# Loading the expert weights from SyncE and the token tiles from GpSimd in a mixture-of-experts phase

## The chip, the cores and the metric

The kernel runs on one core of a Trainium2 chip. The metric is device time in microseconds; the kernel before took 1849.86 us, the median of 3 runs (1849.61 to 1853.22). The engines are TensorE (PE, with its weight loads shown apart as PEld), VectorE (DVE), ScalarE (ACT), GpSimd (POOL) and SyncE (SP). SP, ACT and POOL can each issue DMAs; a "q" behind an engine's name in a row (SPq, ACTq) stands for its instruction sequencer, which issues them.

## The reference, cut to what matters

The input x has 4 x 1024 tokens of width 256. A state-space block comes first, and then a mixture of 8 experts, 2 of which are used for each token:

```
x = x + layernorm(attn(layernorm(x)))
h = layernorm(x)
logits = h @ gate_w
top_v, top_i = top_k(logits, 2);  top_p = softmax(top_v)
g = h @ Wg[e];  u = h @ Wu[e]                # 256 x 704 for each expert e
d = (silu(g) * u) @ Wd[e]                    # 704 x 256
expert_out = sum over the token's two experts of top_p * d
shared = silu(h @ Sg) * (h @ Su) @ Sd
x = x + layernorm(expert_out + shared)
```

Everything is float32. The change touches only how the operands of `g`, `u` and `d` get into SBUF.

## The kernel before, in words

`phase1` (to about 1,190 us of the span) computes the state-space block, the shared expert and the routing. It leaves four things in DRAM: the rows after the first residual (`x1_d`), the shared expert's result (`sh_d`, "sum_scratch" in the profile), and the normalised rows sorted by expert (`xs_d`, "expert_in_scratch"), each with its token number and its two gates appended. In SBUF it leaves the tables `te` and `tab`, which say for each tile of 128 sorted rows which expert it belongs to and at which row of `xs_d` it starts.

`phase2` walks over NT = 71 such tiles. Tiles of one expert lie next to each other, eight or nine of them on average. Each engine has its own instruction stream, in the order in which it is written, and they meet on semaphores:

- TensorE, in iteration t: `pe_gate(t)` (8 matmuls into bG, L1120), `pe_turn_h(t-1)` (6 transposes, L1144), `pe_up(t)` (8 matmuls into bU, L1120), `pe_turn_in(t+1)` (2 transposes of the next input tile, L1152), `pe_down(t-1)` (12 matmul instructions into bD, L1163). `pe_gate` waits until its expert's four weight DMAs have landed (`s_wt`), `pe_turn_in` until its input tile has (`s_in`).
- ScalarE, in iteration t: silu of bG (L1298), the copy of bHA to `hT` (L1304), the copy of bX to `xtT` (L1309). In front of them it also loads the weights: expert 0 at once, and at the head of iteration t = -1 to 5 it waits until expert t+1 has landed and issues the four DMAs of expert t+2 (L1223 to L1227). One expert is 704 + 704 + 704 KB.
- VectorE computes the gate (L1175), copies bHB, multiplies silu by bU, and scales bD by the gate into `yt` (L1346).
- GpSimd adds `yt` to the token's rows of `sum_scratch` with an indirect DMA that accumulates (L1259, "the scatter" below), one for each tile, and never two in flight: it waits for the landing of the one before (`s_ys`).
- SyncE loads the input tiles `xt` (132 KB each, L1239). There are NX = 4 buffers, so it runs up to four tiles ahead, held back only until the scatter of the tile four before has landed. The row number comes from `tab` through a register (`value_load`, L1238). From tile 35 on it also loads the eight pieces `x1s` (512 KB each), which are wanted after the last tile. After the last tile it reloads the sums, and stores the output.

Of the kernel before, what the change touches and what calls it, by code (L numbers as in the profile page):

```python
# [7 lines left out]
U32 = mybir.dt.uint32  # L8
ALU = mybir.AluOpType
# [3 lines left out]
P = 128  # L13
DM = 256
# [3 lines left out]
E = 8  # L18
TOPK = 2
FI = 704  # L20
# [5 lines left out]
KD = DM // P  # L26
# [3 lines left out]
NT = NTOK * TOPK // P + E - 1  # L30
RW = DM + 8
TOK, P1, P2, I1 = DM, DM + 1, DM + 2, DM + 3
SPARE = E * CAP
# [36 lines left out]
def build(nc, x, norm_w, in_proj_w, conv_w, dt_w, dt_b, A_log, B_w, C_w, D_skip, out_proj_w,  # L70
          gate_w, Wg, Wu, Wd, Sg, Su, Sd, out):
    x_rows = x.rearrange("b t d -> (b t) d")
    out_rows = out.rearrange("b t d -> (b t) d")

    x1_d = nc.dram_tensor("x1_scratch", (NTOK, DM), F32).ap()
    sh_d = nc.dram_tensor("sum_scratch", (NTOK + P, DM), F32).ap()
    xs_d = nc.dram_tensor("expert_in_scratch", (SPARE + E * P, RW), F32).ap()
    b_d = nc.dram_tensor("b_scratch", (NCH * NS, CH), F32).ap()

    with ExitStack() as top:  # L80
        def sem(name):
            return top.enter_context(nc.semaphore(name))

        def sbp(name, shape, dt=F32):
            return top.enter_context(nc.sbuf_tensor(name, shape, dt))

        ident = sbp("ident", [P, P])
        base = sbp("base", [P, E])
        padi = sbp("padi", [P, E], U32)
        iota_e = sbp("iota_e", [P, E])  # L90
        te = sbp("te", [P, NT + 1])
        tab = sbp("tab", [1, 2, NT + 1], I32)

        phase1(nc, sem, x_rows, norm_w, in_proj_w, conv_w, dt_w, dt_b, A_log, B_w, C_w, D_skip,
               out_proj_w, gate_w, Sg, Su, Sd, b_d, x1_d, sh_d, xs_d, ident, base, padi, iota_e, te, tab)
        phase2(nc, sem, Wg, Wu, Wd, x1_d, sh_d, xs_d, out_rows, ident, te, tab)
# [969 lines left out]
def phase2(nc, sem, Wg, Wu, Wd, x1_d, sh_d, xs_d, out_rows, ident, te, tab):  # L1066
    with ExitStack() as ctx:
        def sb(name, shape, dt=F32):
            return ctx.enter_context(nc.sbuf_tensor(name, shape, dt))
# [4 lines left out]
        NF = len(FIT)  # L1074
        NB4 = 4
        NX = 4
        UT = 4
        NU = NTOK // P // UT
        w_g = sb("w_g", [P, E * KD * FI])
        w_u = sb("w_u", [P, E * KD * FI])  # L1080
        w_d = sb("w_d", [P, E * NF * DM])
        xt = sb("xt", [P, NX, RW])
# [4 lines left out]
        yt = sb("yt", [P, 2, DM])  # L1087
        gt = sb("gt", [P, 2])
        x1s = sb("x1s", [P, NU, UT, DM])
# [4 lines left out]
        s_wt = sem("s_wt")  # L1094
        s_in = [sem(f"s_in{i}") for i in range(NX)]
        s_tx = sem("s_tx"); s_kx = sem("s_kx"); s_g = sem("s_g"); s_gu = sem("s_gu"); s_si = sem("s_si"); s_h = sem("s_h")
# [11 lines left out]
        s_x1u = sem("s_x1u"); s_acc = [sem(f"s_acc{u}") for u in range(NU)]; s_out = sem("s_out")  # L1108
# [72 lines left out]
        def unit_rows(d, u):  # L1181
            return d[u * UT * P:(u + 1) * UT * P, :].rearrange("(j p) d -> p j d", p=P)
# [21 lines left out]
        def pool_stats(e, u):  # L1204
            e.wait_ge(s_st, 2 * u + 2)
            e.tensor_scalar(va[:, u, :], mv[:, u, :, 1], 1.0, EPS_LN, ALU.mult, ALU.add).then_inc(s_va, 1)  # L1206
            newton(e, s_rr, s_nn, s_nm, u, mv[:, u], va[:, u], rr[:, u], tn, nm[:, u])

        def act_root(e, u):
            e.wait_ge(s_va, u + 1)  # L1210
            e.activation(rr[:, u, :], va[:, u, :], ACT.Ln).then_inc(s_rl, 1)
            e.wait_ge(s_rl, u + 1)
            e.activation(rr[:, u, :], rr[:, u, :], ACT.Exp, scale=-0.5).then_inc(s_rr, 1)

        def act_norm(e, u):
            e.wait_ge(s_nm, u + 1)
            for q in range(UT):
                e.activation(acc[:, u, q, :], acc[:, u, q, :], ACT.Identity, scale=rr[:, u, q:q + 1], bias=nm[:, u, q:q + 1]).then_inc(s_no3, 1)

        def weights(e, x_):  # L1220
            n = NF - 1
            o = x_ * KD * FI
            e.dma_start(w_g[:, o:o + KD * FI].rearrange("p (k n) -> p k n", k=KD), Wg[x_].rearrange("(k p) n -> p k n", p=P)).then_inc(s_wt, 16)  # L1223
            e.dma_start(w_u[:, o:o + KD * FI].rearrange("p (k n) -> p k n", k=KD), Wu[x_].rearrange("(k p) n -> p k n", p=P)).then_inc(s_wt, 16)  # L1224
            o = x_ * NF * DM
            e.dma_start(w_d[:, o:o + n * DM].rearrange("p (k n) -> p k n", k=n), Wd[x_][0:n * P, :].rearrange("(k p) n -> p k n", p=P)).then_inc(s_wt, 16)  # L1226
            e.dma_start(w_d[0:FI - n * P, o + n * DM:o + NF * DM], Wd[x_][n * P:FI, :]).then_inc(s_wt, 16)  # L1227

        block = ctx.enter_context(nc.Block())

        @block.sync
        def _(e):
            for t in range(NT):
                if t >= NX:
                    e.wait_ge(s_tx, t + 1 - NX)
                    e.wait_ge(s_gt, t + 1 - NX)
                    e.wait_ge(s_ys, 16 * (t + 1 - NX))
                row = e.value_load(tab[0:1, 1, t:t + 1], min_val=0, max_val=SPARE + (E - 1) * P)  # L1238
                e.dma_start(xt[:, t % NX, :], xs_d[bass.ds(row, P), :]).then_inc(s_in[t % NX], 16)  # L1239
                if t >= NT // 2 and t - NT // 2 < NU:  # L1240
                    u = t - NT // 2
                    e.dma_start(x1s[:, u, :, :], unit_rows(x1_d, u)).then_inc(s_x1u, 16)
            e.wait_ge(s_dn, NT)
            e.wait_ge(s_ys, 16 * NT)
            for u in range(NU):
                e.dma_start(acc[:, u, :, :], unit_rows(sh_d, u)).then_inc(s_acc[u], 16)
            for u in range(NU):
                e.wait_ge(s_o, UT // 2 * (u + 1))
                e.dma_start(unit_rows(out_rows, u), x1s[:, u, :, :]).then_inc(s_out, 16)
            e.wait_ge(s_out, 16 * NU)  # L1250

        @block.gpsimd
        def _(e):
            for t in range(NT):
                e.wait_ge(s_in[t % NX], 16 * (t // NX + 1))
                e.wait_ge(s_yt, t + 1)
                if t:
                    e.wait_ge(s_ys, 16 * t)
                e.indirect_dma_start(out=sh_d, out_offset=bass.IndirectOffsetOnAxis(ap=xt[:].bitcast(U32)[:, t % NX, TOK:TOK + 1], axis=0),  # L1259
                                     in_=yt[:, t % 2, :], in_offset=None, compute_op=ALU.add).then_inc(s_ys, 16)  # L1260
            for u in range(NU):
                pool_stats(e, u)

# [21 lines left out]

        @block.scalar
        def _(e):
            weights(e, 0)
            for t in range(-1, NT + 1):
                if t + 2 < E:  # L1290
                    e.wait_ge(s_wt, 64 * (t + 2))
                    weights(e, t + 2)
                if 0 <= t < NT:
                    e.wait_ge(s_g, t + 1)
                    if t >= 2:
                        e.wait_ge(s_h, t - 1)
                    for f in range(2):
                        i = e.activation(sgm[:, t % 2, f * FH:(f + 1) * FH], bG[f][:, 0:FH], ACT.Silu)  # L1298
                    i.then_inc(s_si, 1)
                if t >= 1:  # L1300
                    e.wait_ge(s_th, t)
                    if t >= 3:
                        e.wait_ge(s_dn, t - 2)
                    e.copy(hT[:, (t - 1) % 2, 0:NB4, :].rearrange("p k q -> p (k q)"), bHA[:]).then_inc(s_ka, 1)  # L1304
                if t + 1 < NT:
                    e.wait_ge(s_tx, t + 2)
                    if t + 1 >= 2:
                        e.wait_ge(s_gu, t)
                    e.copy(xtT[:, (t + 1) % 2, :, :].rearrange("p k q -> p (k q)"), bX[:, 0:KD * P]).then_inc(s_kx, 1)  # L1309
            e.preload_act_table_set(LOGEXP)  # L1310
            for u in range(NU + 1):
                if u < NU:
                    act_root(e, u)
                if u:
                    act_norm(e, u - 1)
# [59 lines left out]
```

## Time and profile before

| quantity | value |
|---|---|
| median of 3 runs | 1849.86 us |
| profiled execution, its own time | 1849.61 us |
| its span | 1847.9 us |
| mean granted TensorE clock | 0.95 of full |
| start of `phase2`'s first weight DMA | 1196.3 us |
| last tile's down matmuls end | about 1806 us |
| TensorE busy, 1300 to 1795 us | every slice full |

The profiled execution's own time is 1.7 us above its span and 0.25 us below the median. The page divides the span into 40 slices of 46.2 us; `phase2` begins near the end of slice 26. Rows of a timeline have the start, the time taken, engine, line, operation and operands, and in brackets how long the engine had been idle before and what ended that.

### The profile page before, as it was taken

What the parts mean: (1) busy time and instruction counts of PE and PEld (TensorE: products, weight loads), DVE (VectorE), ACT (ScalarE), POOL (GpSimd) and SP (SyncE); (2) the same over time, 40 slices, a digit from 0 to 9 for tenths busy, and PEclk for the clock granted to TensorE, in tenths of its full rate; (3) what the DMA queues carried; (4) which work ended last, traced back from release to release, by engine and by line L of the source; (5) the groups of instructions that cost most, each with busy time, mean ns of one, the idle gap of its engine ahead of it and who ended that gap; (6) DMA issues with size and microseconds to landing.
All of it is one profiled execution on the core that took longest, in us unless ns stands there. A gap on an engine that the chain in (4) does not pass through costs nothing. (4 is left out here: it accounts for less than half of the span.)

```text
span 1847.9 us, 23292 instructions
## 1 busy us (share of the span) xinstructions
PE 1595.0 (86%) x6828; PEld 1031.9 (56%) x6828; DVE 1170.2 (63%) x1953; ACT 857.9 (46%) x1498; POOL 993.6 (54%) x1121
## 2 busy tenths in 40 slices
PE   5788898898998998998998775379999999999990
PEld 2344555555644645645555444256777777777770
DVE  1399999898999898998989993212222222222225
ACT  3566657567567577576675562111212212122124
POOL 0578678778778788788788872301211212212114
PEclk9899999999999999999999887689999999999996
DMA  3111112111211111111112101284212233122116
GB/s 94 47 40 47 46 42 83 64 58 40 70 58 45 60 59 48 63 58 53 56 43 81 45 30 47 85 267 135 32 33 33 34 78 80 33 35 33 32 30 188
DMA packets 89801, 115.67 MB, mean 63 GB/s; under 512 B 10992, under 2 KB 66000, under 8 KB 89680
## 3 DMA queue, kind: packets, MB, share of 16 engines
q1 hardware_dynamic: 61536, 73.63, 13.3%
q0 software_dynamic: 13680, 19.05, 5.9%
q10 hardware_dynamic: 14464, 21.50, 3.4%
q8 instruction: 61, 1.00, 0.2%
q14 instruction: 60, 0.49, 0.1%
HBM read 81.05 MB, written 33.10 MB: 62 GB/s over the span
## 5 line engine op out<-in xcount | busy, mean ns | idle before, releaser
L894 POOL TENSOR_TENSOR bb<-u,br 128x512 f32<-128x512 f32 x512 | 645.1, 1272 | 181.8 <-DVE hh L749 179.7
L615 ACT ACTIVATE bA<-dt,a_neg 128x512 f32<-128x512 f32 x512 | 353.4, 692 | 293.1 <-DVE hh L749 287.8
L480 PEld LDWEIGHTS bH<-ident,hh 128*128 128x128 f32 x2048 | 254.3, 146 | 297.4 <-issue 153.3
L480 PE MATMUL bH<-ident,hh 128*128 128x128 f32 x2048 | 324.3, 284 | 70.4 <-DVE hh L749 56.3
L1259 POOL DMA_INDIRECT sum_scratch<-yt,xt x71 | 110.3, 1554 | 510.6 <-DVE yt L1346 493.6
L749 DVE TENSOR_TENSOR_SCAN hh<-bA,bb 128x512 f32<-128x512 f32 x256 | 306.5, 1210 | 45.6 <-ACT bA L615 35.5
L749 DVE TENSOR_TENSOR_SCAN hh<-bA,hl,bb 128x512 f32<-128x512 f32 x256 | 322.5, 1271 | 17.7 <-ACT bA L615 17.7
L766 DVE SCALAR_TENSOR_TENSOR yT<-bH,bc,yT 128x512 f32<-128x512 f32 x360 | 262.8, 730 | 32.6 <-PE bH L480 32.1
L1298 ACT ACTIVATE sgm<-bG 128x352 f32<-128x352 f32 x142 | 58.1, 461 | 336.6 <-PE bG L1120 300.3
L1163 PE MATMUL bD<-w_d,hT 128*128 x852 | 197.7, 382 | 5.1 <-ACT hT L1304 5.1
L1120 PE MATMUL bG<-w_g,xtT 128*128 x568 | 183.5, 467 | 8.5 <-ACT xtT L1309 8.5
L1120 PE MATMUL bU<-w_u,xtT 128*128 x568 | 179.8, 459 | 0.0
L1163 PEld LDWEIGHTS bD<-w_d,hT 128*128 128x128 f32 x852 | 157.6, 192 | 25.1 <-issue 6.1
L1339 DVE TENSOR_TENSOR hm<-sgm,bU 128x352 f32<-128x352 f32 x142 | 67.6, 518 | 154.8 <-issue 126.4
L1120 PEld LDWEIGHTS bG<-w_g,xtT 128*128 128x128 f32 x568 | 109.4, 193 | 59.2 <-issue 11.4
L491 PE MATMUL bY<-hs,ident 128*128 128x512 f32 x256 | 138.1, 622 | 0.0
L380 PE MATMUL A<-xc,w_dt 128*128 128x512 f32 x256 | 129.5, 596 | 6.4 <-ACT dt L546 6.4
L1120 PEld LDWEIGHTS bU<-w_u,xtT 128*128 128x128 f32 x568 | 102.5, 190 | 45.4 <-issue 0.2
L361 PE MATMUL A<-xin,w_tap 128*128 128x512 f32 x256 | 124.5, 595 | 0.0
L1331 DVE COPY hT<-bHB 128x128 f32<-128x128 f32 (+1 forms) x142 | 34.1, 282 | 139.2 <-PE bHB L1144 139.2
L1346 DVE TENSOR_SCALAR yt<-bD,gt 128x256 f32<-128x256 f32 x71 | 34.3, 484 | 133.0 <-PE bD L1163 133.0
L634 ACT ACTIVATE hs<-bH,bc 128x512 f32<-128x512 f32 x128 | 87.8, 686 | 52.2 <-PE bH L480 49.8
(175 smaller groups left out, 1871.1 us busy)
## 6 DMA issues: line engine op xcount, KB each, us to landing
br<-b_scratch SPq DMA_DIRECT2D x128, 256.0 KB, 3.2
xt<-expert_in_scratch SPq DMA_DIRECT2D x71, 132.0 KB, 2.1
w_g<-in_L_ffn_Wg_dram ACTq DMA_DIRECT2D x8, 704.0 KB, 4.3
w_u<-in_L_ffn_Wu_dram ACTq DMA_DIRECT2D x8, 704.0 KB, 6.0
w_d<-in_L_ffn_Wd_dram ACTq DMA_DIRECT2D x8, 640.0 KB, 7.5
xp<-in_L_attn_x_dram SPq DMA_DIRECT2D x8, 512.0 KB, 4.9
xr<-in_L_attn_x_dram SPq DMA_DIRECT2D x8, 512.0 KB, 5.0
x_scratch<-xr SPq DMA_DIRECT2D x8, 512.0 KB, 3.2
```

The costliest lines, as they stand in the source:

```text
L361: i = e.matmul(at(b, c)[:], w_tap[:, d, q, :], xin[:, d, q:q + CH], start=(q == 0), stop=(q == TAPS - 1))
L380: i = e.matmul(at(b, c)[:], w_dt[:, q, m * P:(m + 1) * P], xcs[:, q, :], start=(q == 0), stop=(q == ND - 1))
L480: i = e.transpose(bH[g % NH][:, q * P:(q + 1) * P], hh[:, (n - 1) % 2, q, d * P:(d + 1) * P], ident[:])
L491: e.matmul(bY[:], ident[:], hs[:, q % 2, :], start=(q % NS == 0), stop=(q % NS == NS - 1)).then_inc(s_ya, 1)
L615: e.activation(bA[g % NA][:], dt[c % 2][:, d, :], ACT.Exp, scale=a_neg[:, d, n:n + 1]).then_inc(s_a, 1)
L634: e.activation(hs[:, q % 2, :], bH[(c * SLOTS + k) % NH][:], ACT.Identity, scale=bc[cs % 2][:, 0, NS + q % NS:NS + q % NS + 1]).then_inc(s ...
L749: e.tensor_tensor_scan(hh[:, n % 2, d, :], bA[g % NA][:], bb[:, k % NB, :], hl[:, n, d:d + 1] if c % 2 else 0.0, ALU.mult, ALU.add).then_i ...
L766: e.scalar_tensor_tensor(out=yy[:, d, :], in0=bH[g % NH][:], scalar=cm, in1=yy[:, d, :], op0=ALU.mult, op1=ALU.add).then_inc(s_y, 1)
L894: e.tensor_tensor(bb[:, k % NB, :], u[c % 2][:, d, :], br[:, n % NR, :], ALU.mult).then_inc(s_bb, 1)
L1120: i = e.matmul(banks[f][:, 0:FH], xtT[:, t % 2, k, :], w[:, bass.ds(ex * (KD * FI) + (k * FI + f * FH), FH)], start=(k == 0), stop=(k == K ...
L1163: i = e.matmul(bD[:, 0:DM], hT[:, t % 2, q, :], w_d[:, bass.ds(ex * (NF * DM) + q * DM, DM)], start=(q == 0), stop=(q == NF - 1))
L1259: e.indirect_dma_start(out=sh_d, out_offset=bass.IndirectOffsetOnAxis(ap=xt[:].bitcast(U32)[:, t % NX, TOK:TOK + 1], axis=0), in_=yt[:, t ...
```

## The change

The `weights` function goes away. SyncE now issues all weights: the four DMAs of an expert, then a wait until all four have landed, then the next expert; right behind the last it issues the eight `x1s` loads, without a wait between them. ScalarE issues nothing any more and waits for no weights. GpSimd gets the loads of the input tiles: its stream becomes load 0, load 1, load 2, scatter 0, load 3, scatter 1, and so on, in which load t+1 stands in front of scatter t-1. Each load keeps its waits and its `value_load`.

```
         @block.sync
         def _(e):
-            for t in range(NT):
-                if t >= NX:
-                    e.wait_ge(s_tx, t + 1 - NX)
-                    e.wait_ge(s_gt, t + 1 - NX)
-                    e.wait_ge(s_ys, 16 * (t + 1 - NX))
-                row = e.value_load(tab[0:1, 1, t:t + 1], min_val=0, max_val=SPARE + (E - 1) * P)
-                e.dma_start(xt[:, t % NX, :], xs_d[bass.ds(row, P), :]).then_inc(s_in[t % NX], 16)
-                if t >= NT // 2 and t - NT // 2 < NU:
-                    u = t - NT // 2
-                    e.dma_start(x1s[:, u, :, :], unit_rows(x1_d, u)).then_inc(s_x1u, 16)
+            n = NF - 1
+            for x_ in range(E):
+                (the four dma_start of the old weights(e, x_), unchanged)
+                e.wait_ge(s_wt, 64 * (x_ + 1))
+            for u in range(NU):
+                e.dma_start(x1s[:, u, :, :], unit_rows(x1_d, u)).then_inc(s_x1u, 16)
             e.wait_ge(s_dn, NT)
...
         @block.gpsimd
         def _(e):
-            for t in range(NT):
-                e.wait_ge(s_in[t % NX], 16 * (t // NX + 1))
-                e.wait_ge(s_yt, t + 1)
-                if t:
-                    e.wait_ge(s_ys, 16 * t)
-                e.indirect_dma_start(out=sh_d, ... tile t ..., compute_op=ALU.add).then_inc(s_ys, 16)
+            for t in range(-1, NT + 1):
+                if t + 1 < NT:
+                    if t + 1 >= NX:
+                        e.wait_ge(s_tx, t + 2 - NX)
+                        e.wait_ge(s_gt, t + 2 - NX)
+                        e.wait_ge(s_ys, 16 * (t + 2 - NX))
+                    row = e.value_load(tab[0:1, 1, t + 1:t + 2], min_val=0, max_val=SPARE + (E - 1) * P)
+                    e.dma_start(xt[:, (t + 1) % NX, :], xs_d[bass.ds(row, P), :]).then_inc(s_in[(t + 1) % NX], 16)
+                if t >= 1:
+                    e.wait_ge(s_in[(t - 1) % NX], 16 * ((t - 1) // NX + 1))
+                    e.wait_ge(s_yt, t)
+                    if t >= 2:
+                        e.wait_ge(s_ys, 16 * (t - 1))
+                    e.indirect_dma_start(out=sh_d, ... tile t - 1 ..., compute_op=ALU.add).then_inc(s_ys, 16)
...
         @block.scalar
         def _(e):
-            weights(e, 0)
             for t in range(-1, NT + 1):
-                if t + 2 < E:
-                    e.wait_ge(s_wt, 64 * (t + 2))
-                    weights(e, t + 2)
```

## Rows read from the trace of the kernel before

**Rows 1.** The page's slices: TensorE's busy tenths and the DMA engines'.

```profile
PE   5788898898998998998998775379999999999990
DMA  3111112111211111111112101284212233122116
```

**Rows 2.** The page's part 4: the chain that ended last, by line.

```profile
PE bD L1163 9%; PE bU L1120 8%; PE bG L1120 8%; DMA w_d<-in_L_ffn_Wd_dram 3%; PE bHA L1144 2%; PE bHB L1144 1%; PE bX L1152 1%; DMA sum_scratch<-yt,xt 0%; POOL rr L109 0%; ACTq L1226 0%; ACTq L1224 0%; DMA w_g<-sum_scratch 0%; POOL va L1206 0%; ACTq L1223 0%; POOL nm L102 0%
```

**Rows 3.** Timeline of the first two tiles, 1196 to 1220 us.

```profile
1196.26 0.41 ACTq L1223 DMA_DIRECT2D w_g<-in_L_ffn_Wg_dram  x1
...
1206.41 0.37 ACTq L1223 DMA_DIRECT2D w_g<-in_L_ffn_Wg_dram  x1
...
1208.74 0.37 ACT L1309 COPY xtT<-bX 128x256 f32<-128x256 f32 x1 [34.16 <-issue]
...
1209.26 4.77 PE L1120 MATMUL bG<-w_g,xtT 128*128 x8 [5.62 <-ACT xtT L1309]
...
1216.98 1.28 ACT L1298 ACT_TABLE_LOAD   x1 [7.87 <-issue]
...
1219.50 4.17 PE L1120 MATMUL bG<-w_g,xtT 128*128 x8 [2.89 <-ACT xtT L1309]
```

**Rows 4.** Timeline, the last iteration held up by weights.

```profile
1264.73 4.54 PE L1163 MATMUL bD<-w_d,hT 128*128 x12 [2.00 <-ACT hT L1304]
...
1269.10 2.53 PE L1120 MATMUL bG<-w_g,xtT 128*128 x8
```

**Rows 5.** Windows of 10 us: busy by engine, TensorE's clock, DMA share, GB/s.

```profile
1250.00:1260.00 10.00, 8.50 (x39) 6.17 (x38) 2.35 (x7) 1.57 (x4) 1.54 (x1) 1.00 0.78 243
1260.00:1270.00 10.00, 8.00 (x28) 5.74 (x27) 2.02 (x6) 1.57 (x4) 0.00 (x0) 0.83 0.82 245
1270.00:1280.00 10.00, 10.00 (x45) 7.32 (x44) 2.68 (x9) 1.80 (x5) 2.82 (x2) 1.00 0.17 27
```

**Rows 6.** Timeline of one steady tile, 1400 to 1409 us.

```profile
1400.53 0.48 DVE L1346 TENSOR_SCALAR yt<-bD,gt 128x256 f32<-128x256 f32 x1 [1.80 <-PE bD L1163]
...
1401.75 1.55 POOL L1259 DMA_INDIRECT sum_scratch<-yt,xt  x1 [6.65 <-DVE yt L1346]
...
1405.43 0.15 PEld L1152 LDWEIGHTS bX<-ident,xt 128*128 128x128 f32 x1
...
1408.73 0.48 DVE L1346 TENSOR_SCALAR yt<-bD,gt 128x256 f32<-128x256 f32 x1 [1.80 <-PE bD L1163]
```

**Rows 7.** Two scatters back to back on GpSimd in phase 1: the second's row.

```profile
1179.87 0.96 POOL L979 DMA_INDIRECT expert_in_scratch<-zro,padi  x1 [0.30 <-issue]
```

**Rows 8.** SyncE's lines 1238 and 1239: ns least/median/most, first and last start.

```profile
L1238 SPq TENSOR_LOAD <-tab x71: 262/267/473, 1196.3 to 1782.8; - x71
L1239 SPq DMA_DIRECT2D xt<-expert_in_scratch x71: 337/338/373, 1197.3 to 1783.5; - x71
```

**Rows 9.** Line 1239, SyncE's loads from 1300 us on.

```profile
DMA to landing us min/median/max: 1.9/2.1/3.4
```

**Rows 10.** Line 979, GpSimd's eight plain scatters of phase 1.

```profile
DMA to landing us min/median/max: 2.4/2.4/2.4
```

**Rows 11.** Tile sum_scratch, GpSimd's 61 accumulating scatters, 1300 to 1800 us.

```profile
DMA to landing us min/median/max: 3.5/3.8/4.2
```

**Rows 12.** Windows of the steady tile, columns as in rows 5.

```profile
1403.50:1404.00 0.50, 0.50 (x4) 0.29 (x3) 0.45 (x2) 0.50 (x2) 0.00 (x0) 1.00 0.54 29
...
1405.00:1405.10 0.10, 0.10 (x1) 0.03 (x1) 0.00 (x0) 0.00 (x0) 0.00 (x0) 1.00 0.24 31
...
1407.20:1407.30 0.10, 0.10 (x2) 0.07 (x2) 0.00 (x0) 0.00 (x0) 0.00 (x0) 1.00 0.03 11
...
1408.00:1408.10 0.10, 0.10 (x2) 0.08 (x1) 0.00 (x0) 0.00 (x0) 0.00 (x0) 1.00 0.06 21
```

**Rows 13.** Line 1239, the one load issued at 1253 us, amid weights.

```profile
DMA to landing us min/median/max: 6.2/6.2/6.2
```

**Rows 14.** Line 1259, the one scatter issued at 1231.0 us, amid weights.

```profile
DMA to landing us min/median/max: 7.6/7.6/7.6
```

More of the change, by code:

```diff
@@ L1218, in act_norm @@
                 e.activation(acc[:, u, q, :], acc[:, u, q, :], ACT.Identity, scale=rr[:, u, q:q + 1], bias=nm[:, u, q:q + 1]).then_inc(s_no3, 1)
[L1220 to L1227, printed above, removed]
         block = ctx.enter_context(nc.Block())
@@ L1232, in _ @@
         def _(e):
-            for t in range(NT):
-                if t >= NX:
-                    e.wait_ge(s_tx, t + 1 - NX)
-                    e.wait_ge(s_gt, t + 1 - NX)
-                    e.wait_ge(s_ys, 16 * (t + 1 - NX))
-                row = e.value_load(tab[0:1, 1, t:t + 1], min_val=0, max_val=SPARE + (E - 1) * P)
-                e.dma_start(xt[:, t % NX, :], xs_d[bass.ds(row, P), :]).then_inc(s_in[t % NX], 16)
-                if t >= NT // 2 and t - NT // 2 < NU:
-                    u = t - NT // 2
-                    e.dma_start(x1s[:, u, :, :], unit_rows(x1_d, u)).then_inc(s_x1u, 16)
+            n = NF - 1
+            for x_ in range(E):
+                o = x_ * KD * FI
+                e.dma_start(w_g[:, o:o + KD * FI].rearrange("p (k n) -> p k n", k=KD), Wg[x_].rearrange("(k p) n -> p k n", p=P)).then_inc(s_wt, 16)
+                e.dma_start(w_u[:, o:o + KD * FI].rearrange("p (k n) -> p k n", k=KD), Wu[x_].rearrange("(k p) n -> p k n", p=P)).then_inc(s_wt, 16)
+                o = x_ * NF * DM
+                e.dma_start(w_d[:, o:o + n * DM].rearrange("p (k n) -> p k n", k=n), Wd[x_][0:n * P, :].rearrange("(k p) n -> p k n", p=P)).then_inc(s_wt, 16)
+                e.dma_start(w_d[0:FI - n * P, o + n * DM:o + NF * DM], Wd[x_][n * P:FI, :]).then_inc(s_wt, 16)
+                e.wait_ge(s_wt, 64 * (x_ + 1))
+            for u in range(NU):
+                e.dma_start(x1s[:, u, :, :], unit_rows(x1_d, u)).then_inc(s_x1u, 16)
             e.wait_ge(s_dn, NT)
@@ L1253, in _ @@
         def _(e):
-            for t in range(NT):
-                e.wait_ge(s_in[t % NX], 16 * (t // NX + 1))
-                e.wait_ge(s_yt, t + 1)
-                if t:
-                    e.wait_ge(s_ys, 16 * t)
-                e.indirect_dma_start(out=sh_d, out_offset=bass.IndirectOffsetOnAxis(ap=xt[:].bitcast(U32)[:, t % NX, TOK:TOK + 1], axis=0),
-                                     in_=yt[:, t % 2, :], in_offset=None, compute_op=ALU.add).then_inc(s_ys, 16)
+            for t in range(-1, NT + 1):
[11 more added lines that the diff above has]
+                        e.wait_ge(s_ys, 16 * (t - 1))
+                    e.indirect_dma_start(out=sh_d, out_offset=bass.IndirectOffsetOnAxis(ap=xt[:].bitcast(U32)[:, (t - 1) % NX, TOK:TOK + 1], axis=0),
+                                         in_=yt[:, (t - 1) % 2, :], in_offset=None, compute_op=ALU.add).then_inc(s_ys, 16)
             for u in range(NU):
```

## The prediction

> **What bounds the kernel now.** I read the page's slices first. `phase2` begins in slice 26; from there TensorE's row is full to the last slice, and the DMA engines' row is high for two slices and then falls to 1 to 3 [rows 1]. So there are two stages: a short one in which weights stream in, and a long one in which TensorE alone is the limit. The chain that ended last says the same: nearly all of it in this phase is matmuls, and 3% of the span hangs on weight DMAs [rows 2]. The reader is to see that only the first stage has something to win, and to look in the second for anything that the change could put in front of TensorE.
>
> **First stage, what it removes.** The weights of expert 0 are issued from 1196.26, and ScalarE comes out of its wait for them at 1206.41; only after issuing the next expert does it copy `xtT`, at 1208.74, and the first gate matmuls start at 1209.26. Silu of tile 0 then stands behind the wait for expert 1, so its table load starts at 1216.98 and gate 1 at 1219.50 [rows 3]. The later waits cost less each, up to 2.00 us in front of the down matmuls at 1264.73, and gate 6 starts at 1269.10 [rows 4]. From then on a tile takes 8.20 us (`yt` at 1400.53, the next at 1408.73) [rows 6].
>
> With the waits gone from ScalarE, gate 0 can start as soon as the weights of expert 0 are there: 1206.4 and about 0.4 us of release, so 1206.8. Its matmuls take 4.77 us at the low clock, as now, to 1211.6. The table load (1.28) and silu lie beside the up matmuls, eight of the same shape as gate 6's 2.53 [rows 4], to 1214.1; the turn and the copy of the next tile follow, and gate 1 starts at about 1214.9. Then 8.2 us a tile: gate 2 at 1223.1, gate 6 at 1255.9. Against 1269.10 that is **13.2 us won**. If gate 1 is as slow as now (4.17 for 2.53) it is 11.5. The weights of experts 1 to 7 are not missed: a tile of expert 1 comes eight or nine tiles in, about 70 us after the first, and the last expert's weights are in near 1270 as now, since the pace (wait, then four DMAs) is the same.
>
> The move of the weights to SyncE costs nothing by itself: behind its waits stand only `x1s`, wanted after the last tile.
>
> **Second stage, what it adds.** The input tiles move from a queue that was up to four tiles ahead to GpSimd's, where the order is scatter t-2, load t+1, scatter t-1. Load t+1 stands behind scatter t-2, and scatter t-2 waits for `yt` of that tile, which comes with the end of TensorE's iteration t-1. TensorE wants the tile in `pe_turn_in(t+1)`, in iteration t. So from load 3 on, 68 loads are in a loop: down matmuls, `yt`, scatter, load, turn, down matmuls. Its parts are in one steady tile [rows 6]: from `yt` (1400.53) to the scatter's start (1401.75) 1.22; the scatter on GpSimd 1.55; then 0.30 between two DMAs on GpSimd [rows 7]; the load, L; from the turn's weight load (1405.43) to the next `yt` (1408.73) 3.30. The period is 6.37 + L. **The loop is hidden only if L is at most 8.20 - 6.37 = 1.83 us**; what L has above it is a stall on each tile.
>
> The trace has no plain load issued by GpSimd, so L is bounded. From below: the same load on SyncE takes 2.1 from issue to landing (1.9 at least) [rows 9]: a stall of 0.27. GpSimd's plain scatters of the same 132 KB take 2.4 [rows 10]: 0.57. But both stand in a queue that is free. Here the load follows an accumulating scatter on the same queue: issued at 1401.75, its packets run from about 1403.5 to 1405.05 [rows 12], and it lands 3.8 after issue, at 1405.55 [rows 11]. If packets of one queue go in order, the load's can't begin before 1405.05. SyncE's load has packets from 1407.2 to 1408.05, 0.85 us [rows 12]; with 0.4 from last packet to landing (as the scatter's 1405.1 to 1405.55) the load lands at 1406.25 to 1406.3. It would have been issued at 1401.75 + 1.55 + 0.30 = 1403.60, so L is 2.65, and the stall 0.8. From above: reading the row number takes 0.7 us on SyncE (1782.8 to 1783.5, first 1196.3 to 1197.3) [rows 8]. I count it at nothing, as GpSimd's sequencer can do it during the scatter's 1.55; without that cover the load starts 0.7 later, at 1404.3, and with 2.4 lands at 1406.7: a stall of 1.3. I take 0.8, since it comes from the row of what stands directly in front, and keep 0.27 and 1.35 as ends.
>
> The Trainium skill has a price for such a DMA (DMA: Bandwidth & Descriptors, Anatomy of one DMA — SWDGE (gpsimd) path): about 2.0 us fixed and bytes over 436e3. For 135,168 bytes this gives, as an estimate, 2.31 us, a stall of 0.48, and by it a total near 1891 us; no load of this kind is in the trace of before, and its 2.4 for a scatter of that size agrees with it nearly.
>
> **The same loop while weights stream.** Before, tiles were fetched early enough not to feel the weights. Loads 3 and after now sit in the loop during that stage: a load issued amid weights took 6.2 us [rows 13], a scatter 7.6 instead of 3.8 [rows 14]. With L = 6 the period is 12.4, a stall of 4.2. After an idle stretch of 2.00 us the down matmuls took 4.54 at a clock of 0.83 in that window (in part at 1.2 GHz) [rows 4, 5], against some 2.75 (the 3.30 above less about 0.5 for the turn), while the window with 1.5 us idle kept 1.00 [rows 5]. So each such tile costs another 1.8, together 6.0. How long: from gate 2 (1223) until the weights are in (1270, where the DMA share falls to 0.17 [rows 5]) and `x1s` behind them, 8 x 512 KB at 245 GB/s [rows 5], 17 us, to 1287. That is 64 us, at 14.2 a tile 4 tiles: **24 us lost**. Least, if loads fall in the gaps between experts: 8.
>
> **The sum**, against the profiled execution's 1849.61 (its span is 1847.9; the median is 0.25 above): -13.2 + 24 + (68 - 4) x 0.8 = 51.2, so +62.0: **1911.6 us**, and the same 1912 against the median. The tail after the last tile does not change: SyncE is free by then, and the reload waits for the last scatter as before.
>
> **The rivals.**
>
> - *The load does not queue behind the scatter* (packets mix, or the ring is free sooner): L 2.1 to 2.4, stall 0.27 to 0.57, 17 to 36 us, with the rest of the sum 1878 to 1897; say 1888. For it: the free-queue rows. Against it: the scatter's packets hold 0.54 of the engines' time at 1403.5 and still 0.24 after 1405.0 [rows 12]. The skill's price comes out here.
> - *Faster: the load is hidden.* It needs L under 1.83 in the steady stage and gaps between the weight batches to hit in the first. GpSimd's descriptor work for a plain load would have to be short and its packets go between the scatter's. Then -13.2 and 0 to 8 back: 1836 to 1844, say 1840. It decides at L = 1.83; SyncE's least in the steady stage is 1.9, which speaks against it. Even at no steady stall the 24 us of the first stage would make it slower.
> - *The load waits longer*: the row number isn't read under the scatter, or the queue holds the load until the scatter has landed (1405.55, and 1.2 more: 1406.75). Both give about 1.35 a tile, 86 us, in all 1947.
> - *The stall passes 2 us*: both of these together, and the clock falls every tile as after 1262. (2.0 + 1.8) x 64 = 243 us: about 2100.
> - *The change does nothing*: weights hidden and tiles too. The 13 us in the timeline are plain, so little speaks for it.
>
> **How the numbers follow.** Likeliest, a stall of 0.8: chance 0.46, 1912. No queueing, 1888: 0.25. Longer wait, 1947: 0.15. Clock lost, 2100: 0.04. Hidden load, 1840: 0.08. Nothing: 0.02. Less than 0.2% either way (3.7 us) is about what a measurement of this kernel can't tell from no change. The range reaches from 1860 (below the no-queue case, where the first stage costs less than 24) to 1960 (above the longer wait), and leaves out the hidden load, the lost clock and the ends of the others. Faster 0.08, same 0.03, slower 0.89.
>
> **What would show it.** Right: in the steady stage a tile takes about 9.0 us instead of 8.20; TensorE's idle time stands in front of bX (L1152), ended by the DMA of `xt`; the load starts on GpSimd within 0.4 us of the scatter's end and lands 2.6 after; gate 0 starts near 1206.8 and gate 1 near 1215; between 1225 and 1287 some four tiles take 12 to 14 us; ScalarE has no weight waits. Wrong, step by step: L from GpSimd under 1.83, or a load whose packets run beside the scatter's (then 1840 or 1888); a gap of a microsecond between scatter and load (then 1947); a clock below 1.00 in the steady stage. A wait of another engine behind the late tile that I have not seen, such as VectorE's gate (L1175), which also needs it and stands ahead of the copies of bHB, would lengthen the period beyond 6.37 + L.

## The result and the profile after

The changed kernel takes 1900.96 us in the median of 4 runs (1899.01 to 1904.16) against 1850.09 (now 4 runs too): slower by 2.73%, ratio 1.0273 with a 95% interval of 1.0252 to 1.0293. The forecast was 1912 us, slower, in a range of 1860 to 1960. Its profiled execution took 1905.28 us with a span of 1903.7, so it is 4.3 us above its own median; the differences below are taken between spans, 55.8 us.

The slices, and part 4 of the page, the chain by line:

```profile
PE   5788898998998998988987765579999999999991
PEclk9899999999999999999999796799999999999996
DMA xt<-expert_in_scratch 13%; PE bD L1163 10%; DVE yt L1342 2%; PE bX L1152 2%; POOLq L1252 1%; DVE gt L1175 1%; POOL sum_scratch L1259 1%; DVE gt L1177 1%; PE bG L1120 0%; DMA w_d<-in_L_ffn_Wd_dram 0%; DMA sum_scratch<-yt,xt 0%; PE bU L1120 0%; POOL rr L109 0%; POOLq L1253 0%; DMA w_g<-sum_scratch 0%
```

TensorE's tenths look as full as before [rows 1]; a stall of 8% does not show in tenths. The chain shows it. Before, it ran through all of TensorE's groups, and 3% of it through `w_d` [rows 2]. Now it runs through only two of them, bX and bD, and the gate and up matmuls have nearly left it: in their place stands the landing of `xt`, 13% of the span.

The first tiles, timeline from 1196 us (the lines that answer to [rows 3, 4]):

```profile
1196.85 0.37 SPq L1227 DMA_DIRECT2D w_g<-in_L_ffn_Wg_dram  x1
...
1205.64 1.28 ACT L1294 ACT_TABLE_LOAD   x1
...
1206.90 4.51 PE L1120 MATMUL bG<-w_g,xtT 128*128 x8 [1.69 <-DMA w_d<-in_L_ffn_Wd_dram]
...
1214.55 2.63 PE L1120 MATMUL bG<-w_g,xtT 128*128 x8 [0.55 <-ACT xtT L1305]
...
1222.85 2.53 PE L1120 MATMUL bG<-w_g,xtT 128*128 x8
...
1232.38 0.69 PE L1152 MATMUL bX<-ident,xt 128*128 128x128 f32 x2 [3.97 <-DMA xt<-expert_in_scratch]
...
1232.86 5.32 PE L1163 MATMUL bD<-w_d,hT 128*128 x12
...
1246.21 0.44 PE L1152 MATMUL bX<-ident,xt 128*128 128x128 f32 x2 [2.64 <-DMA xt<-expert_in_scratch]
...
1246.48 2.78 PE L1163 MATMUL bD<-w_d,hT 128*128 x12
...
1258.50 0.69 PE L1152 MATMUL bX<-ident,xt 128*128 128x128 f32 x2 [3.85 <-DMA xt<-expert_in_scratch]
...
1258.98 4.22 PE L1163 MATMUL bD<-w_d,hT 128*128 x12
...
1281.65 0.44 PE L1152 MATMUL bX<-ident,xt 128*128 128x128 f32 x2 [4.20 <-DMA xt<-expert_in_scratch]
...
1281.92 4.47 PE L1163 MATMUL bD<-w_d,hT 128*128 x12
```

Gates 0, 1 and 2 start at 1206.90, 1214.55 and 1222.85: the gain is there. From 1223 on the turn of the next tile (bX) waits for its landing, up to 4.20 us beyond the matmuls before it. Behind the three waits of 3.85 to 4.20 us the down matmuls (L1163) take 4.22 to 5.32 instead of 2.78; behind the one of 2.64 they don't.

One steady tile (answers to [rows 6]):

```profile
1455.60 0.48 DVE L1342 TENSOR_SCALAR yt<-bD,gt 128x256 f32<-128x256 f32 x1 [2.43 <-PE bD L1163]
...
1456.86 1.60 POOL L1259 DMA_INDIRECT sum_scratch<-yt,xt  x1 [6.61 <-DVE gt L1177]
...
1457.93 1.13 POOL L1253 DMA_DIRECT2D xt<-expert_in_scratch  x1
...
1461.50 0.20 PEld L1152 LDWEIGHTS bX<-ident,xt 128*128 128x128 f32 x2 [1.11 <-DMA xt<-expert_in_scratch]
...
1464.60 0.48 DVE L1342 TENSOR_SCALAR yt<-bD,gt 128x256 f32<-128x256 f32 x1 [2.60 <-PE bD L1163]
```

From `yt` to `yt` it is 9.00 us here, 8.91 in the median of the 54 tiles between 1300 and 1780 us, 8.95 in their mean; before it was 8.20 in each. The load starts 1.07 after the scatter. GpSimd's rows of 1310 to 1780 us give the load's own time in ns and its landing in us (least/median/most):

```profile
L1253 POOL DMA_DIRECT2D xt<-expert_in_scratch x52: 838/1136/1159, 1315.6 to 1771.9; - x52
...
DMA to landing us min/median/max: 3.2/3.4/3.6
```

On SyncE's queue the median was 2.1 us [rows 9]. Windows of the same tile (answers to [rows 12], same columns):

```profile
1458.30:1458.80 0.50, 0.50 (x5) 0.40 (x4) 0.18 (x1) 0.50 (x3) 0.50 (x2) 1.00 0.00 0
1458.80:1459.30 0.50, 0.50 (x3) 0.30 (x2) 0.30 (x2) 0.46 (x1) 0.26 (x1) 1.00 0.98 37
1459.30:1459.80 0.50, 0.50 (x3) 0.38 (x2) 0.00 (x0) 0.00 (x0) 0.00 (x0) 1.00 0.70 94
1459.80:1460.30 0.50, 0.50 (x3) 0.29 (x2) 0.00 (x0) 0.00 (x0) 0.00 (x0) 1.00 1.05 190
1460.30:1460.80 0.50, 0.50 (x3) 0.09 (x1) 0.00 (x0) 0.00 (x0) 0.00 (x0) 1.00 0.62 186
```

The DMA engines, quiet until 1458.8, are then busy with scatter and load back to back for some 2.1 us, where before the scatter's packets and the load's stood 2 us apart. TensorE is busy through all of these windows and runs out of work after 1460.8.

The sizes of the packets tell which transfer they belong to: the scatter's have 1 KB, the load's, on GpSimd, 4.2 KB (4224 bytes, four rows each). The DMA view of 1459.0 to 1459.9 us, and of 1460.4 to 1461.2:

```profile
DMA packets 82, 0.08 MB, mean 92 GB/s; under 512 B 1, under 2 KB 82, under 8 KB 82
...
DMA packets 33, 0.07 MB, mean 90 GB/s; under 512 B 16, under 2 KB 16, under 8 KB 33
```

In the first stretch not one packet is above 2 KB, so none is the load's. In the second nothing of 1 KB is left: 17 packets are the load's, and the other 16 are shorter than 512 bytes. Only in the half microsecond between them do both kinds occur (15 of the load's 32). So the load's packets follow the scatter's, as the prediction supposed.

The account, from these starts:

| part | forecast | measured |
|---|---|---|
| start, gate 6 if each tile took 8.20 after gate 2: 1222.85 + 32.8 = 1255.65 against 1269.10 | -13.2 | -13.4 |
| first stage, `yt` of tile 0 at 1223.05 to `yt` of tile 5 at 1286.43, less 5 x 8.20 | +24 | +22.4 |
| the other 65 steps from `yt` to `yt`, 575.5 us against 529.0 | +51.2 | +46.6 |
| sum | +62.0 | +55.6 |

That is the difference of the spans, 55.8, to 0.2 us.

### The profile page after: what moved, and what is told of

Same layout as the page of the kernel before. It is cut to its first block and busy times, and to the rows that moved or that the text cites. A ratio compares the mean times of both kernels' runs of the same rounds, so it can differ in the third digit from the quotient of the medians.

```text
span 1903.7 us, 23292 instructions
## 1 busy us (share of the span) xinstructions
PE 1613.4 (85%) x6828; PEld 1030.7 (54%) x6828; DVE 1170.3 (61%) x1953; ACT 858.3 (45%) x1498; POOL 1039.9 (55%) x1192
## 3 DMA queue, kind: packets, MB, share of 16 engines
q10 hardware_dynamic: 4224, 4.19, 0.7%
## 5 line engine op out<-in xcount | busy, mean ns | idle before, releaser
L1163 PE MATMUL bD<-w_d,hT 128*128 x852 | 203.2, 390 | 0.8 <-ACT hT L1300 0.8
L1163 PEld LDWEIGHTS bD<-w_d,hT 128*128 128x128 f32 x852 | 160.3, 195 | 21.0 <-issue 1.0
L1305 ACT COPY xtT<-bX 128x256 f32<-128x256 f32 x71 | 26.4, 372 | 227.7 <-PE bX L1152 227.7
```

Source lines behind the costliest of these rows:

```text
L1163: i = e.matmul(bD[:, 0:DM], hT[:, t % 2, q, :], w_d[:, bass.ds(ex * (NF * DM) + q * DM, DM)], start=(q == 0), stop=(q == NF - 1))
```

## The experiments

The ratio is to runs of the kernel before on the same chip, with its 95% interval. Texts in parentheses inside a code block stand for code left out.

**1. The weights' half alone.** Both kinds of load on SyncE; ScalarE issues nothing, as in the changed kernel, and GpSimd has only the scatters, as before:

```
@block.sync
+            weights(e, 0)
             for t in range(NT):
                 (waits, value_load and tile load as before)
+                if NX <= t < NX + E - 1:
+                    e.wait_ge(s_wt, 64 * (t + 1 - NX))
+                    weights(e, t + 1 - NX)
```

> The half of the change that takes the weights off ScalarE, alone: both kinds of load on SyncE, one expert's weights behind each of the tile loads 4 to 10, scatters alone on GpSimd. My theory (the weights' waits on ScalarE cost 13 us, the tile loads on GpSimd cost the rest): 8.20 us a tile from the first tiles on, gate 6 near 1256, total 1836 to 1838. Rival (the 13 us are lost to something else, such as transfers that crowd each other): 1846 to 1850, with stalls between 1230 and 1290.

Measured: 1838.80 us, ratio 0.9940 (0.9923 to 0.9957), 0.8 us above the expected range and, with experiments 9 and 10, the fastest here. Windows of its trace, the stage with weights and the one without:

```profile
1230.00:1290.00 60.00, 59.57 (x263) 44.16 (x262) 17.39 (x51) 12.06 (x29) 10.87 (x7) 1.00 0.82 250
1290.00:1790.00 500.00, 499.63 (x2192) 371.44 (x2191) 142.64 (x426) 101.56 (x243) 94.78 (x61) 1.00 0.24 46
```

With the DMA engines at 0.82 for 60 us TensorE is idle for 0.4 of them. So crowded transfers cost nothing by themselves where a tile is loaded well ahead. The gain forecast is real. Of its 13.2 us the spans show 9.9: two tiles took 8.87 and 8.82, 1.3 us together, because their loads, held on SyncE behind the last weights, had lost most of their lead and landed 6.7 and 5.9 us after issue; and the first `yt` came at 1225.19 instead of 1223.05, 2.1 us later than in the changed kernel (experiment 9).

**2. The tiles' half alone.** Weights on ScalarE as before, tile loads and scatters on GpSimd as in the changed kernel, on SyncE only `x1s`:

```
@block.sync
-            (tile loads)
             for u in range(NU):
+                e.wait_ge(s_dn, NT // 2 + u)
                 e.dma_start(x1s[:, u, :, :], unit_rows(x1_d, u)).then_inc(s_x1u, 16)
```

> The other half alone: tile loads on GpSimd in the order of the changed kernel, weights on ScalarE as before; x1s stay on SyncE, from tile 35 on. My theory: the steady tile takes 8.9 us as in the changed kernel, 0.7 x 64 = 45 us, and the first stage pays both ScalarE's waits and slow tile loads, so 1905 to 1920. Rival (the steady stall comes from the weights' move, not the tiles'): near 1850.

Measured: 1903.38 us, ratio 1.0293 (1.0272 to 1.0313). Tiles of 1300 to 1780 us take 8.91 in the median, exactly as with the whole change. Its waits of 1300 to 1800 us, engine and line waited for, us in total, times, longest:

```profile
PEld bX L1152 <- DMA xt<-expert_in_scratch: 58.1, 55, 2.2
PE bX L1152 <- DMA xt<-expert_in_scratch: 27.3, 55, 1.6
```

The two rows overlap in time; the second is what the matmuls lose, 0.50 us a tile. The other 0.2 of the stall is the turn's weight load, which now starts with its matmuls and not under the ones before. The steady stall belongs to the tiles' move alone. The total came 2 us under the expected range: the first stage paid less. ScalarE's waits and the slow tile loads overlap in it, and `x1s` no longer falls in it; which of the two saved how much is not shown.

**3. The same queue, one place earlier.**

```
-            for t in range(-1, NT + 1):
-                if t + 1 < NT:
+            for t in range(-2, NT + 1):
+                if t + 2 < NT:
...
(waits, value_load and load of tile t + 2; scatter of tile t - 1 behind it as it was)
```

> The changed kernel, with each tile load one place earlier in GpSimd's stream (load t+2 ahead of scatter t-1 instead of load t+1). Still GpSimd's queue, still the same number of DMAs. Theory (the loop down, yt, scatter, load, turn sets the period): the load has a whole tile more, the period goes back to 8.20, total 1837 to 1845, the upper end if the first stage still stalls a little. Rival (GpSimd's queue or its descriptor work is the limit in itself, by throughput): the tile stays at 8.9 us, total near 1900.

Measured: 1848.28 us over 10 runs, ratio 0.9994 (0.9982 to 1.0005). Each tile from 1300 us on takes 8.20 again, with as many DMAs on GpSimd as in the changed kernel. So it is the loop that cost 46.6 us, not the queue's throughput. The total missed the expected range (1837 to 1845) by 3 us, all in the first stage, where seven tiles took 8.2 to 12.5 (67.7 us where 57.4 would do). GpSimd's row for its loads of 1300 to 1780 us:

```profile
L1253 POOL DMA_DIRECT2D xt<-expert_in_scratch x58: 562/570/582, 1306.5 to 1774.0; - x58
...
DMA to landing us min/median/max: 2.2/2.4/3.7
```

**4. The row number read earlier.**

```
+            row = row_of(0)
             for t in range(-1, NT + 1):
                 (waits)
-                    row = e.value_load(tab[0:1, 1, t + 1:t + 2], ...)
                     e.dma_start(xt[:, (t + 1) % NX, :], ...)
+                    if t + 2 < NT:
+                        row = row_of(t + 2)
                 (scatter t - 1; row_of is the value_load as it was)
```

> The changed kernel, with the register load of the next row number ahead of the scatter instead of between scatter and load, which takes 0.66 us of GpSimd's sequencer out of the way. Theory A (the load's landing is set by its packets waiting for the scatter's on the same DMA queue, as I predicted): the load starts 0.6 earlier but lands at nearly the same time after the scatter's start (4.4 us), tile still 8.8 to 8.9, total 1893 to 1901. Theory B (the sequencer's time between scatter and load sets it): landing 0.66 earlier, stall 0.7 down to 0.1, total 1858 to 1866.

Measured: 1901.22 us, ratio 1.0275 (1.0255 to 1.0294); tile 8.89. One scatter and its load:

```profile
1462.55 1.60 POOL L1263 DMA_INDIRECT sum_scratch<-yt,xt  x1 [6.64 <-DVE gt L1177]
1463.60 1.16 POOL L1255 DMA_DIRECT2D xt<-expert_in_scratch  x1
```

The time is theory A's (0.2 us above its range), but one part of it fell: the load did not start earlier. It starts 1.05 after the scatter with or without the register read in between (1.07). The read costs nothing, as forecast, yet this run alone can't tell whether packets or GpSimd's own work set the landing.

**5. A shorter scatter.**

```
-    in_=yt[:, (t - 1) % 2, :], in_offset=None, compute_op=ALU.add).then_inc(s_ys, 16)
+    in_=yt[:, (t - 1) % 2, :], in_offset=None).then_inc(s_ys, 16)
```

> The changed kernel, with a scatter that overwrites instead of adding, so that the sum over a token's two experts and the shared expert is left out. Phase 1's plain scatters of the same size take 0.96 us on GpSimd and land in 2.4, against 1.60 and 3.9. Theory (the load is late because the scatter in front of it on the same queue takes long): the load lands about 3.1 to 3.4 us after the scatter's start instead of 4.5, the steady tile goes back to 8.20, total about 1855 (first stage still slow). Rival (the load is slow on GpSimd by itself, 3.4 to 3.6 us from its start): the steady tile stays near 8.9.

Measured: 1852.79 us, ratio 1.0015 (1.0005 to 1.0025). Tile 8.20 in the median. The load's rows:

```profile
L1253 POOL DMA_DIRECT2D xt<-expert_in_scratch x57: 552/552/554, 1315.2 to 1776.8; - x57
...
DMA to landing us min/median/max: 2.3/2.4/2.5
```

Same order, same queue, and the load starts 1.07 after the scatter as in the changed kernel. It lands 3.4 after the scatter's start instead of 4.5, and the stall is gone. The load is not slow on GpSimd; it is slow behind an accumulating scatter.

**6. Half the bytes, the same number of rows.**

```
-    e.indirect_dma_start(out=sh_d, ...
-                         in_=yt[:, (t - 1) % 2, :], ...
+    e.indirect_dma_start(out=sh_d.rearrange("n (h d) -> (n h) d", h=2), ...
+                         in_=yt[:, (t - 1) % 2, 0:DM // 2], ...
```

> The changed kernel, with a scatter that adds only the first 128 of 256 columns, at another place of the same scratch, so that half of the experts' sum is left out: the same number of rows and descriptors, half the bytes. The row read ahead changed nothing, as the load's start stayed 1.05 us after the scatter's; so what is left is either the descriptors or the packets. Theory A (packets of the scatter hold the DMA engines): packets of 512 bytes take less, the load lands 0.3 to 0.7 earlier, tile 8.2 to 8.6. Theory B (the making of the descriptors on GpSimd, 1.60 and 1.13 us overlapped, sets it): landing and tile unchanged at 8.9.

Measured: 1880.52 us in the median of 2 runs, ratio 1.0169 (1.0150 to 1.0188); tile 8.52 in the median.

```profile
L1253 POOL DMA_DIRECT2D xt<-expert_in_scratch x55: 836/1137/1162, 1315.1 to 1777.8; - x55
...
DMA to landing us min/median/max: 2.7/3.0/3.2
```

GpSimd's own times are those of the changed kernel (1137 against 1136 ns for the load, 1.60 us for the scatter), and still the load lands 0.4 earlier and the stall is 0.32 instead of 0.71. So theory A holds for at least half of the stall: the scatter's packets are in the load's way. For the rest, packets that remain and descriptors are not separated by a run. An estimate: alone on GpSimd a load lands 1.8 us after the end of its own row (2.4 less 0.57, experiment 3). Behind the scatter its row ends 1.07 + 1.14 = 2.2 after the scatter's start, so with no packets in its way it would land at about 4.0. It does land at 4.5, and 3.8 would be hidden. About 0.5 of the 0.71 would then be packets, and 0.2 the longer row. (For experiment 5 the same working gives 1.07 + 0.55 + 1.8 = 3.4, as measured.)

**7. x1s late.**

```
             for u in range(NU):
+                e.wait_ge(s_dn, NT // 2 + u)
                 e.dma_start(x1s[:, u, :, :], unit_rows(x1_d, u)).then_inc(s_x1u, 16)
```

> The changed kernel, with the eight x1s loads held back until after the down matmuls of tiles 35 to 42. In the changed kernel the tile that met all eight took 14.33 us instead of 8.9. Theory (a tile load that meets a burst lands late): that tile goes to 8.9, and single 512 KB loads later cost up to 0.5 each, total 1896 to 1899. Rival (x1s cost nothing, the slow tile is the weights' doing): 1901.

Measured: 1898.20 us, ratio 1.0251 (1.0234 to 1.0269). In the trace the fifth tile is 8.89 instead of 14.33, but the fourth is 10.92 instead of 8.86. The interval overlaps that of the changed kernel, so the time agrees with the theory but does not prove it; experiment 10 gives better evidence.

**8. Weights spread out.** As 7, and before each expert but the first:

```
             for x_ in range(E):
+                if x_:
+                    e.wait_ge(s_dn, 5 * x_)
```

> The changed kernel with x1s late, and the weights of expert x issued after the down matmuls of tile 5x-1, so that they are spread over the first 36 tiles. Theory (each tile load that meets a batch of weights lands 3 to 4 us late and the clock falls behind it; the batch is issued by the same event as the scatter and the load): each of the 7 batches costs one tile of 14 to 15 us instead of 8.9, 35 to 42 us in all, against 19 in the changed kernel before x1s: total 1910 to 1920. Rival (the crowding of batches on each other is what costs): spread out they are free, total near 1878.

Measured: 1922.71 us, ratio 1.0400 (1.0384 to 1.0415), above the expected 1910 to 1920; the profiled execution was the fastest of the four, 1916.69 us, and what follows is its trace. In the stage with weights just seven tiles stand out, every fifth: 12.29, 14.78, 13.55, 14.49, 13.46, 12.04 and 11.95 us, 30 us above 7 x 8.91, where 35 to 42 were expected. One of them:

```profile
1308.14 0.37 SPq L1229 DMA_DIRECT2D w_g<-in_L_ffn_Wg_dram  x1
...
1310.44 1.13 POOL L1256 DMA_DIRECT2D xt<-expert_in_scratch  x1
...
1317.31 0.69 PE L1152 MATMUL bX<-ident,xt 128*128 128x128 f32 x2 [3.85 <-DMA xt<-expert_in_scratch]
...
1317.79 5.05 PE L1163 MATMUL bD<-w_d,hT 128*128 x12
```

A load issued 2.3 us into a batch lands 6.8 after its issue instead of 3.4, and the down matmuls behind the wait run at a granted clock of 0.54 (mostly the 1.2 GHz level). The rival is refuted: spread out, the batches are not free but cost more (experiment 7, with the same `x1s`, took 1898.20). Each batch here is released by the end of the down matmuls, and so, 2.3 us later, is the load that it delays. In the changed kernel the whole burst met five tiles, one of which, in a gap, took only 8.86; here each of the 7 batches met one.

**9. Expert 0 on ScalarE.** Experiment 1 with this edit:

```
@block.sync
-            weights(e, 0)
@block.scalar
+            weights(e, 0)
             for t in range(-1, NT + 1):
```

> The kernel of the first experiment, with the weights of expert 0 issued by ScalarE at its start, as before, and no wait; experts 1 to 7 stay on SyncE behind tile loads 4 to 10. In the first experiment gate 0 started at 1208.1, as the tile loads stood behind four weight DMAs; here the two go out side by side, as in the changed kernel, whose gate 0 started at 1206.9 and gate 1 at 1214.5. Theory: 1 to 2 us less than the first experiment, 1836 to 1838. Rival (the start is bound by the transfers, not by who issues them): same as the first experiment.

Measured: 1840.96 us, ratio 0.9957 (0.9944 to 0.9969), not the 1836 to 1838 of the theory. The rival holds: the interval overlaps that of experiment 1. From its first weight DMA to gate 0:

```profile
1198.54 0.42 ACTq L1223 DMA_DIRECT2D w_g<-in_L_ffn_Wg_dram  x1
...
1208.75 5.06 PE L1120 MATMUL bG<-w_g,xtT 128*128 x8 [2.62 <-DMA w_d<-in_L_ffn_Wd_dram]
```

10.21 us; it was 10.05 in the changed kernel and 10.35 in experiment 1. Next to nothing is won by another issuer; `phase1` merely ended at slightly different times in these traces (first weight DMA 1196.85 to 1198.54).

**10. Experiments 3 and 7 together.**

> The kernel of the third experiment (each tile load one place earlier on GpSimd) with x1s held back until after tile 35. There seven tiles after the second took 8.2 to 12.5, 10 us more than at 8.20 each, and the 12.5 was the one that met x1s. Theory (what is left of the loss are loads that meet bursts, for longer than the added tile of slack): the 12.5 goes to 8.2 or 9, total 1844 to 1845. Rival (it is the weights' own batches alone): 1848.

Measured: 1840.30 us, ratio 0.9951 (0.9939 to 0.9964), 4 us below the expected range. The interval lies clear of experiment 3's (0.9982 to 1.0005), so holding `x1s` back is worth some 8 us. The 12.5 is gone, and three tiles of 9.26, 9.85 and 9.71 are all that is above 8.20. But the second step, far ahead of `x1s`, was 9.98 in experiment 3 and is 8.20 here, so one trace of each does not tell which tiles owe their time to `x1s`. With the loads on GpSimd nearly the whole gain of the weights' move is to be had: it needs one more tile of lead and no burst that it need not meet.

## Why the prediction was right, and where its terms were off

*The start.* Right. Gate 0 was put at 1206.8, gate 1 at 1214.9, gate 2 at 1223.1; measured 1206.90, 1214.55, 1222.85, and -13.4 us for -13.2. In gate 0 two small errors cancel: the weights were issued 0.6 us later than in the trace of before, and gate 0 started 10.05 us after their issue, not 10.5. Experiment 1 has this part alone and gains 10 us of it over the median.

*The loop.* Right, and shown from both sides: experiment 2 has the stall without the weights' move, experiment 3 loses it by one more place of lead on the same queue. Loads on GpSimd stand behind a scatter that waits for the end of a tile, and the turn wants the load before the next tile can end.

*The load behind the scatter.* The landing was right, the way to it not. The forecast let the load start 0.30 after the scatter's 1.55 (1.85 after its start) and land 2.65 later, 4.50 in all. It starts at 1.07, while the scatter's own row of 1.60 still runs, and takes 3.4: 4.5 in all. So two of its signs of being right failed: the load was to start within 0.4 us of the scatter's end and land 2.6 after. The error in the start did no harm, as the argument from the packets gives a landing and not a duration, and the packets do follow the scatter's. That the figure was met to 0.1 us is in part luck, as two errors nearly cancel: in the tile shown the scatter's last packet ends 3.50 after the scatter's start, not 3.30, and the load's last packet 0.73 after that, not 0.85. Experiments 5 and 6 bear out that the scatter ahead is what delays the load: it lands 3.4 after the start of a plain scatter. Alone on GpSimd it lands in 2.4 us (experiment 3), 0.3 more than on SyncE; that was the row of the rival in which the load does not queue. The Trainium skill's price for a DMA from GpSimd (DMA: Bandwidth & Descriptors, Anatomy of one DMA — SWDGE (gpsimd) path), which comes to an estimated 2.31 us here, agrees with these 2.4; the 3.4 measured behind the accumulating scatter lie above it. The Trainium skill says in DMA: Bandwidth & Descriptors, SWDGE vs HWDGE vs iDMA, that only one queue is allocated to GpSimd's DMAs and that a DMA engine drains its ring packet by packet. The order of the packets from 1459.0 on and the 0.4 us that half the bytes give back agree with it.

*The size of the stall.* The term of the sum that was mis-sized: 0.8 x 64 = 51.2 against 46.6. The forecast took 3.30 us from the turn's weight load to `yt` from a tile in which that weight load ran early, under the last up matmuls [rows 6]. When the tile is late it starts with its matmuls, and the same stretch is 3.10 (1461.50 to 1464.60). The tile shown adds up to 1.26 from `yt` to the scatter, 4.60 to the load's landing, 0.04 to the turn and 3.10 to `yt`: 9.00. With the median landing of 4.5 it is 8.9, a stall of 0.71.

*Reading the row number.* Counted at nothing; experiment 4 confirms it.

*The first stage.* Mechanism right, size nearly: 24 for 22.4. Loads amid weights land in 5.6 to 7.2 us here (3.4 once, in a gap), as the 6.2 of [rows 13] said. There were four slow tiles, as forecast, 7.0, 2.9, 5.7 and 6.1 us above 8.20, and between them the one in the gap, 0.7 above. The idle time in front of the turns was 3.97, 2.64, 3.85 and 4.20, 14.7 in all for a forecast of 16.8. The clock's share was overstated: forecast were 1.8 us behind each of four, 7.2 in all; it fell behind three of them, where the down matmuls lost 2.5, 1.4 and 1.7, 5.7 in all.

*What is left.* Of the 11 us between 1912 and 1901, 6.4 are these terms, and 4.3 are that the profiled execution was above its own median.

## What to carry to other kernels

Before a load moves to another engine's queue, ask what stands in front of it there and what that waits for: a load behind an instruction that waits for the tile before it is in the loop of that tile, and its whole latency has to fit in what TensorE has left to do. One place earlier in the order was worth 50 us here, without a change of engine. And a burst of transfers costs loads with tiles of lead next to nothing (1.3 us in experiment 1), but a load without lead that meets it costs its tile 3 to 6 us, even when the batches are spread out (experiment 8).

## What the runs showed of the hardware that was not expected

GpSimd starts a second DMA before it has finished the first: 1.05 us after an accumulating scatter's start, whose own row is 1.60 us. The load's row then grows to 1.14 us, from 0.57 alone; the scatter's is 1.60 in experiment 3 too, where no load overlaps it. Behind a plain scatter of 1.01 us the load takes 0.55.

In each kernel with the loop and the accumulating scatter two tiles of the steady stage took longer, always the same two: 9.7 to 9.9 us for the 39th step between tiles, 10.1 to 10.2 for the 56th (the changed kernel, experiments 2 and 4). The load is not to blame. The scatter in front of it starts late, 2.2 and 2.6 us after `yt` instead of 1.26:

```profile
1735.07 1.60 POOL L1259 DMA_INDIRECT sum_scratch<-yt,xt  x1 [8.18 <-issue]
```

The `yt` before it was at 1732.51. The data of these tiles are not the reason either, as the same scatters start on time in the kernel before and in experiment 3. In the kernel before it is the 61st tile's scatter that is late, 1.98 after `yt` instead of 1.22, and nothing waits for it. What holds GpSimd up there stays open.

How long TensorE waited does not by itself tell whether its clock falls. Windows of the down matmuls, behind 2.64 us idle and behind 3.85 in the changed kernel, and behind 2.00 in the kernel before:

```profile
1246.48:1249.20 2.72, 2.72 (x15) 2.35 (x14) 0.00 (x0) 0.37 (x1) 0.00 (x0) 1.00 1.02 339
1258.98:1263.10 4.12, 4.12 (x14) 3.38 (x14) 0.00 (x0) 0.37 (x1) 0.00 (x0) 0.64 0.50 133
...
1264.80:1268.20 3.40, 3.40 (x8) 2.73 (x9) 0.30 (x1) 0.07 (x1) 0.00 (x0) 0.50 1.05 387
```

The granted clock was 1.00 (2.4 GHz) behind the wait of 2.64 us, and fell to 0.50 (1.2 GHz) behind the shorter one of 2.00 as behind those of 3.85 and more.
